# Shift and scale of four layer norms as columns on transposed tiles, and stores moved from the first block to the Mamba block

## The diff under test

The shift and the scale (plus one) are held as columns, one value for each feature on its partition, in `mcol`. For the first norm TensorE makes these columns directly, by products with the weights as the stationary side; for the other three norms it transposes slices of the modulation rows. Transposed tiles are scaled and shifted by VectorE out of the bank into a fp32 buffer, from which both halves are made. The row passes of VectorE and GpSimd and the broadcast loads of shift and scale go, except in the MoE of layer 0, where VectorE makes the full rows after the norm. The gate rows of layer 0 and the zeros of the expert slots are stored from the Mamba block, and the modulation products of layer 1 are made there.

```diff
+        mcol = const[:, C_IOTA + P // 2:C_IOTA + P].rearrange("p (n r k b) -> p n r k b", n=4, r=2, k=KD)
...
-        def norm_dve(dve, n, meanwhile=None, later=None):
+        def norm_tmp(n, j):
+            if n == 1:
+                return norm_oe[j % 2]
+            return h[:, 2 * j:2 * j + 2].rearrange("p a d -> p (a d)")
+
+        def norm_dve(dve, n, banks, meanwhile=None, later=None):
...
-            dve.wait_ge(ld_ss, 16 * (n + 1))
-            for t in range(NT):
-                dve.wait_ge(norm_x, n * NT + t + 1)
-                nc.vector.tensor_tensor(h[:, t, :], h[:, t, :], mod[:, t // 2, D:2 * D], ALU.mult).then_inc(norm_chain, 1)
-
-        def norm_pool(pool, n):
-            pool.wait_ge(ld_ss, 16 * (n + 1))
-            for t in range(NT):
-                pool.wait_ge(norm_chain, n * NC + 2 * NT + 3 + t + 1)
-                nc.gpsimd.tensor_tensor(h[:, t, :], h[:, t, :], mod[:, t // 2, 0:D], ALU.add).then_inc(norm_h, 1)
-
-        def norm_dve_lo(dve, n, banks):
-            for j in range(NT // 2):
+            def rest(j):
                 dve.wait_ge(norm_hi, n * NT // 2 + j + 1)
                 cols = slice(2 * j * P, (2 * j + 2) * P)
-                nc.vector.tensor_tensor(hT_lo[:, :, cols], banks[j % 2][:, :].rearrange("p (k t) -> p k t", k=KD),
+                nc.vector.tensor_tensor(hT_lo[:, :, cols], norm_tmp(n, j).rearrange("p (k t) -> p k t", k=KD),
                                         hT_hi[:, :, cols].bitcast(F32), ALU.subtract).then_inc(norm_hT, 1)
+            for j in range(NT // 2):
+                dve.wait_ge(norm_tr, n * NT // 2 + j + 1)
+                if j >= 2 and n == 1:
+                    dve.wait_ge(norm_hT, n * NT // 2 + j - 1)
+                for k in range(KD):
+                    nc.vector.tensor_scalar(norm_tmp(n, j)[:, k * 2 * P:(k + 1) * 2 * P], banks[j % 2][:, k * 2 * P:(k + 1) * 2 * P],
+                                            mcol[:, n, 1, k, j:j + 1], mcol[:, n, 0, k, j:j + 1],
+                                            ALU.mult, ALU.add).then_inc(norm_full, 1)
+                if j:
+                    rest(j - 1)
+            rest(NT // 2 - 1)
...
         def norm_pe(pe, n, banks):
             for j in range(NT // 2):
-                pe.wait_ge(norm_h, n * NT + 2 * j + 2)
+                pe.wait_ge(norm_x, n * NT + 2 * j + 2)
+                if n == 0 and j == 1:
+                    pe.wait_ge(mod_chain, 2)
                 if j >= 2:
-                    pe.wait_ge(norm_hT, n * NT // 2 + j - 1)
+                    pe.wait_ge(norm_full, n * NT + 2 * (j - 1))
...
-        def norm_act_copy(act, n, banks):
-            for j in range(NT // 2):
-                act.wait_ge(norm_tr, n * NT // 2 + j + 1)
-                nc.scalar.copy(hT_hi[:, :, 2 * j * P:(2 * j + 2) * P],
-                               banks[j % 2][:, :].rearrange("p (k t) -> p k t", k=KD)).then_inc(norm_hi, 1)
+        def norm_act_copy(act, n, j):
+            act.wait_ge(norm_full, n * NT + 2 * j + 2)
+            nc.scalar.copy(hT_hi[:, :, 2 * j * P:(2 * j + 2) * P],
+                           norm_tmp(n, j).rearrange("p (k t) -> p k t", k=KD)).then_inc(norm_hi, 1)
...
+        def mod_cols(dve):
+            dve.wait_ge(pe_mod, 1)
+            c = bank[1][:, 0:2 * KD * B].rearrange("p (r k b) -> p r k b", r=2, k=KD)
+            nc.vector.tensor_copy(mcol[:, 0, 0], c[:, 0]).then_inc(mod_chain, 1)
+            nc.vector.tensor_scalar(mcol[:, 0, 1], c[:, 1], 1.0, None, ALU.add).then_inc(mod_chain, 1)
...
 # block 1, SyncE
-                sp.wait_ge(mod_chain, 2)
-                sp.dma_start(rows[0, :, 0:2 * D], mrow[:, 0, 0:2 * D]).then_inc(st_mod, 16)
-                sp.wait_ge(st_mod, 16)
-                load_shift_scale(sp, 0)
-                sp.wait_ge(mod_chain, MC)
-                sp.dma_start(rows[0, :, 2 * D:6 * D], mrow[:, 0, 2 * D:6 * D]).then_inc(st_mod, 16)
-                sp.wait_ge(st_mod, 32)
-                load_gate(sp, 0)
-                sp.wait_ge(dve_zero, 1)
-                for th in range(2):
-                    sp.dma_start(x_slots[th * NT * P:(th + 1) * NT * P, :].rearrange("(t p) d -> p t d", p=P),
-                                 y_acc[:, :, :]).then_inc(st_zero, 16)
 # block 1, ScalarE
-                split_hi(act, 0)
...
-                norm_act_copy(act, 0, bank[0:2])
+                act.wait_ge(ld_a, 16 * NW)
+                for j, (raw, w) in enumerate(parts):
+                    norm_act_copy(act, 0, j)
+                    nc.scalar.copy(w[:, 0, 0], raw).then_inc(act_whi, 1)
 # block 1, TensorE
-                mod_products(0)
-                pe.wait_ge(ld_mod1, 16)
-                mod_products(1)
+                for r in range(2):
+                    for k in range(KD):
+                        c0 = (r * KD + k) * B
+                        for kk in range(KD):
+                            last = nc.tensor.matmul(bank[1][:, c0:c0 + B], wmod[:, 0, kk, r * D + k * P:r * D + (k + 1) * P],
+                                                    cs[:, kk * B:(kk + 1) * B], start=kk == 0, stop=kk == KD - 1)
+                last.then_inc(pe_mod, 1)
+                mod_products(0, (1, 2))
                 norm_pe(pe, 0, bank[0:2])
 # block 2, SyncE, ahead of the stores of the decays
+                sp.wait_ge(mod_chain, MC)
+                sp.dma_start(rows[0, :, 2 * D:6 * D], mrow[:, 0, 2 * D:6 * D]).then_inc(st_mod, 16)
+                sp.wait_ge(dve_zero, 1)
+                for th in range(2):
+                    sp.dma_start(x_slots[th * NT * P:(th + 1) * NT * P, :].rearrange("(t p) d -> p t d", p=P),
+                                 y_acc[:, :, :]).then_inc(st_zero, 16)
+                sp.wait_ge(st_mod, 16)
+                load_gate(sp, 0)
 # block 2, TensorE
+                pe.wait_ge(ld_mod1, 16)
+                mod_products(1, (0, 1, 2))
                 project(0, 0)
                 project(0, 1)
                 pe.wait_ge(dve_setup, 3)
...
                 pe.wait_ge(mod_chain, MC + 5)
+                for n in range(1, 4):
+                    for r in range(2):
+                        for k in range(KD):
+                            c0 = n % 2 * 3 * D + r * D + k * P
+                            o0 = (((n - 1) * 2 + r) * KD + k) * B
+                            last = nc.tensor.transpose(TB[:, o0:o0 + B], mrow[:, n // 2, c0:c0 + P], ident[0:B, 0:B])
+                last.then_inc(pe_mod, 1)
                 for i in range(STEPS):
...
+                    else:
+                        pe.wait_ge(mod_chain, 2 * MC + 1)
 # block 2, VectorE, ahead of the steps
+                dve.wait_ge(pe_mod, 4)
+                nc.vector.tensor_copy(mcol[:, 1:4].rearrange("p n r k b -> p (n r k b)"),
+                                      TB[:, 0:3 * 2 * KD * B]).then_inc(mod_chain, 1)
 # MoE of layer 0, VectorE, after its norm
+                dve.wait_ge(ld_ss, 16)
+                for t in range(NT):
+                    nc.vector.tensor_tensor(h[:, t, :], h[:, t, :], mod[:, t // 2, D:2 * D], ALU.mult).then_inc(norm_h, 1)
+                for t in range(NT):
+                    dve.wait_ge(norm_h, t + 1)
+                    nc.vector.tensor_tensor(h[:, t, :], h[:, t, :], mod[:, t // 2, 0:D], ALU.add).then_inc(norm_h, 1)
```

More of the change, by code:

```diff
@@ L122, in build @@
         norm_h = sem("norm_h")
+        norm_full = sem("norm_full")
         norm_tr = sem("norm_tr")
@@ L126, in build @@
         ld_ss, ld_gt = sem("ld_ss"), sem("ld_gt")
-        NC = 3 * NT + 3
+        NC = 2 * NT + 3
         def norm_stats(n, t):
             nc.vector.bn_stats(stats[:, t, :], x[:, t, :]).then_inc(norm_chain, 1)
-        def norm_dve(dve, n, meanwhile=None, later=None):
+        def norm_tmp(n, j):
[3 more added lines that the diff above has]
+        def norm_dve(dve, n, banks, meanwhile=None, later=None):
             n0 = n * NC
@@ L336, in build, with mod_products, mod_shift @@
         dtT_bank = bank[7]
-        def mod_shift(dve, layer):
-            row, b0 = mrow[:, layer], mod_bank[layer][0]
-            dve.wait_ge(pe_mod, 2 * layer + 1)
+        def mod_products(layer, parts_):
+            for n in parts_:
+                for k in range(KD):
+                    c0 = (layer * KD + k) * B
+                    last = nc.tensor.matmul(mod_bank[layer][n][0:B, :], cs[:, c0:c0 + B],
+                                            wmod[:, layer, k, n * 512:(n + 1) * 512], start=k == 0, stop=k == KD - 1)
+            last.then_inc(pe_mod, 1)
[4 more added lines that the diff above has]
+            nc.vector.tensor_scalar(mcol[:, 0, 1], c[:, 1], 1.0, None, ALU.add).then_inc(mod_chain, 1)
+        def mod_shift(dve):
+            row, b0 = mrow[:, 1], mod_bank[1][0]
+            dve.wait_ge(pe_mod, 3)
             nc.vector.tensor_copy(row[:, 0:D], b0[0:B, 0:D]).then_inc(mod_chain, 1)
@@ L347, in mod_rest @@
             row, (_, b1, b2) = mrow[:, layer], mod_bank[layer]
-            dve.wait_ge(pe_mod, 2 * layer + 2)
```

(47 more changed lines are left out.)

## The computation

```python
# for each of the two layers (L0: Mamba block and 16-expert MoE; L1: attention and 16-expert MoE)
mod = (_silu(c) @ wmod).reshape(B, 6, 1, -1)            # c: 4x256, wmod: 256x1536
sa, ca, ga, sb, cb, gb = (mod[:, i] for i in range(6))  # ga, gb are kept at least 0.25 from zero
h = _layernorm(x) * (1 + ca) + sa
x = x + ga * attn(h)
h = _layernorm(x) * (1 + cb) + sb
x = x + gb * ffn(h)
```

## Baseline

| | before |
|---|---|
| median of 3 executions | 1212.87 us (1211.25 to 1213.95) |
| profiled execution: its own time / its span | 1208.2 us / 1206.4 us |
| busy PE, PEld, DVE | 1032.3 us (86%), 856.3 us (71%), 767.1 us (64%) |
| busy ACT, POOL | 662.5 us (55%), 375.3 us (31%) |
| mean granted TensorE clock | 0.935 of full speed |
| DMA | 59.60 MB, 49 GB/s over the span |

### Its profile

How to read it: one execution, slowest core, us unless ns; L and a number is a source line. 1 busy time by engine, 2 the same in 40 slices (tenths; PEclk the granted TensorE clock), 3 DMA queues, 4 the chain that set the end, 5 groups by cost and what they waited for, 6 DMA issues and landing times. The chain is left out here.

```text
span 1206.4 us, 18971 instructions
## 1 busy us (share of the span) xinstructions
PE 1032.3 (86%) x6813; PEld 856.3 (71%) x6813; DVE 767.1 (64%) x1678; ACT 662.5 (55%) x1212; POOL 375.3 (31%) x337
## 2 busy tenths in 40 slices
PE   4468999999999999999999838694188997999997
PEld 1357887878878788788888625584176885788885
DVE  3886768676776768676776563011667996455555
ACT  3247686777777776777767533131247785322221
POOL 4413434435353363634535360503510001000002
PEclk9679999999999999999999959897588998899999
DMA  7220102001020020100000072272400002400001
GB/s 280 88 84 5 49 6 65 6 5 65 7 64 7 4 66 6 41 30 4 24 4 6 1 193 76 100 205 79 127 35 1 2 2 79 123 1 1 1 1 36
DMA packets 57368, 59.60 MB, mean 49 GB/s; under 512 B 5416, under 2 KB 49164, under 8 KB 57275
## 3 DMA queue, kind: packets, MB, share of 16 engines
q1 hardware_dynamic: 55739, 54.32, 14.9%
q0 software_dynamic: 1536, 4.07, 1.1%
HBM read 50.06 MB, written 8.44 MB: 48 GB/s over the span
## 5 line engine op out<-in xcount | busy, mean ns | idle before, releaser
L196 PE MATMUL bank<-hT_hi,halves 128*128 128x256 f32 (+3 forms) x820 | 272.4, 332 | 17.0 <-DVEq L867 9.9
L862 DVE SCALAR_TENSOR_TENSOR arena<-bank,arena 128x255 f32<-128x255 f32 (+2 forms) x576 | 232.7, 474 | 73.5 <-ACT arena L728 73.5
L197 PE MATMUL bank<-hT_lo,halves 128*128 128x256 f32 (+3 forms) x820 | 252.2, 308 | 0.0
L198 PE MATMUL bank<-hT_hi,halves 128*128 128x256 f32 (+3 forms) x820 | 252.1, 307 | 0.0
L196 PEld LDWEIGHTS bank<-hT_hi,halves 128*128 128x128 f32 (+2 forms) x820 | 153.9, 188 | 39.5 <-issue 18.1
L748 ACT ACTIVATE bank<-bank 128x512 f32<-128x512 f32 x192 | 108.5, 582 | 106.7 <-PE bank L624 106.2
L197 PEld LDWEIGHTS bank<-hT_lo,halves 128*128 128x128 f32 (+2 forms) x820 | 154.0, 188 | 11.3 <-issue 1.6
L198 PEld LDWEIGHTS bank<-hT_hi,halves 128*128 128x128 f32 (+2 forms) x820 | 153.6, 187 | 10.9 <-issue 2.3
L876 DVE TENSOR_TENSOR arena<-bank,arena 128x512 f32<-128x512 f32 x192 | 126.5, 687 | 23.7 <-ACT bank L748 16.3
L728 ACT ACTIVATE arena<-bank,arena 128x256 f32<-128x256 f32 x192 | 98.3, 564 | 56.3 <-PE bank L198 56.3
L653 PE MATMUL bank<-arena 128*128 128x256 f32 x512 | 123.0, 384 | 6.4 <-POOL arena L820 6.4
(11 more groups left out here) (268 smaller groups left out, 1843.0 us busy)
## 6 DMA issues: line engine op xcount, KB each, us to landing
arena<-in_L_attn_Wx SPq DMA_DIRECT2D x8, 512.0 KB, 3.7
arena<-in_L_attn_Wz SPq DMA_DIRECT2D x8, 512.0 KB, 4.9
arena<-in_L_attn_Wout SPq DMA_DIRECT2D x8, 512.0 KB, 4.1
mod<-mod_rows SPq DMA_DIRECT2D x4, 1024.0 KB, 5.3
arena<-in_L_wmod SPq DMA_DIRECT2D x2, 1536.0 KB, 10.3
arena<-in_L_ffn_w_gate SPq DMA_DIRECT2D x8, 352.0 KB
arena<-in_L_ffn_w_up SPq DMA_DIRECT2D x8, 352.0 KB
arena<-in_L_ffn_w_down SPq DMA_DIRECT2D x8, 352.0 KB
```

What stands on the lines that cost most here:

```text
L196: nc.tensor.matmul(out, left[0], right[0], start=first, stop=False)
L197: nc.tensor.matmul(out, left[0], right[1], start=False, stop=False)
L198: return nc.tensor.matmul(out, left[1], right[0], start=False, stop=last)
L862: nc.vector.scalar_tensor_tensor(out=acc[:, p_, m % 2, sh:], in0=pair_of(i, p_)[:, (m % 2) * S:(m % 2 + 1) * S - sh], scalar=conv_w[:, ct, ...
```

## Expected

The start was taken as bound by a chain, not an engine. Start 10.5, small transposes -1, MoE norm +1, attention norm +2 and last norm +2 sum to 14.5 us gained: 1198.5 us, range 1191 to 1206.

## On the chip

The edit saved 1.1% of the run time.

| | before | after |
|---|---|---|
| median of 4 executions | 1212.90 us (1211.25 to 1213.95) | 1198.48 us (1195.19 to 1201.39) |
| ratio | | 0.989, 95% interval 0.986 to 0.992 |
| profiled execution: time / span | 1208.2 / 1206.4 us | 1195.2 / 1193.4 us |

What follows compares the result with a forecast made beforehand.

Steps and rivals of the forecast that it cites:

- the last norm: At the last norm, the chain loses row passes and the last eight transposes leave the path, gaining some 2 us.
- the start: In block 1, the first norm no longer waits for the broadcast and the stores leave; the next block starts 10.5 us earlier.
- the moved products: Layer 1's modulation products, about 6 us, move to block 2, hidden in TensorE's 11.36 us idle before the cumulative sums.
- The small transposes: Twelve small transposes ahead of step 0 of the Mamba block are not hidden: about 1 us lost.
- The attention norm: At the attention norm, the chain loses row passes and the last eight transposes leave the path, gaining some 2 us.
- The MoE norm of layer 0: Gains some 2 us, half given back as VectorE makes full rows in 16 operations, about 7 us against 5.35 us idle.
- The reckoning for a slower kernel: Row operations cost 12 us, moved products and transposes 7 us: 19 against 15.5 us gained, about 1216 us; slower 0.04.

## Looking back

### Why the prediction was right, and where its steps were not

The predicted 1198.5 us and the measured 1198.48 us agree, but partly because errors cancelled: the last norm gave none of its 2 us, and 1.9 us came from a stretch in which the change leaves the code as it was. Below, the lead is how much earlier an operation starts than in the kernel before, both read from the profiled executions, and block 2 is the Mamba block behind the first.

**The main cause is the start.** The prediction said that the first norm waited for shift and scale to go through DRAM and back, that the next block would start 10.5 us earlier, and that it would stay so. It starts 10.12 us earlier (39.13 against 49.25 us), and the cumulative sums behind it 10.13 us earlier: 10 of the 13.0 us between the profiled executions. What makes up the 10.12 us depends on the order in which the parts are added, and runs give one such order. Moving only the stores took 3.35 us off (45.90 us). Moving the second layer's products as well, but keeping the round trip, took off nothing more (45.98 us). Columns beside the moved stores, with the products left in place, brought 42.54 us; columns and both moves 39.13 us. Against 45.98 us the columns are thus worth 6.85 us, and 3.41 us of these come only when the products are out of the way. With columns and products in place, putting the stores back costs 0.34 us (39.47 us), or 0.85 us against a second profiled execution of the same first block, behind which block 2 started at 38.62 us; these starts are good to about half a microsecond.

**The step on the moved products was half a step.** The prediction booked them as a cost that the wait ahead of the cumulative sums hides. Hidden they are: the wait shrank from 11.36 to 7.51 us, and the sums kept their lead. What it did not say is that they had to leave: put back in the first block, they fill TensorE up to 25.6 us, the transposes start at 25.64 instead of 20.99 us, and the next block starts 3.41 us later. A work item that stood in the shadow of a 9 us wait enters the path when the wait goes.

**The small transposes: right.** About 1 us was forecast for twelve of them ahead of the Mamba steps. They hold TensorE from 68.88 to 69.72 us, 0.84 us, and the lead falls from 9.65 us, at the store of the decays, to 8.86 us at the first step.

**The attention norm: right.** 2 us forecast; from the first normalised tile to the first rotation it took 15.20 us before and 13.17 us after. In four more executions with columns it took 13.31 to 13.45 us; what every one of them shows is that TensorE's first product comes 1.76 us or so sooner after the tile (9.16 against 10.92 us).

**The MoE norm of layer 0: the net was right, the reason was not.** It was to gain 2 us and give 1 us back, because VectorE now makes the full rows in 16 operations, about 7 us. The router's products do start 2.07 us earlier relative to the first tile (7.12 against 9.19 us), and 0.78 us is left at VectorE's first shared product. But the 16 operations took 5.5 us (8 in 2.76 us, twice), and VectorE still sat idle 0.63 us behind them, so they did not hold the path here. The rows there show TensorE instead: it waited 0.58 us for the second half of the norm, and its products of 512 columns then took 0.63 us each, against 0.39 us a few us later. In two other executions, where these products took 0.39 us, the row operations did hold the path, by about 0.25 us, and VectorE's first shared product came 14.74 and 14.75 us after the first tile (15.46 us here, 16.24 us before): the norm then gained 1.5 us. The reckoning for a slower kernel, 19 us lost against 15.5 us gained, had these operations at 12 us; it also took their price off the gain once already, so that its own terms give about 1215 us and not 1216 us.

**The last norm: wrong.** 2 us were forecast from the shorter chain and the eight transposes that leave the path; the lead went from 13.20 to 13.26 us. The wait that the forecast left out is VectorE's for ScalarE. Ahead of its first scaling VectorE makes the low half of the router's weights, and for it waits 4.92 us until ScalarE, behind eight normalised tiles and two weight copies, has made the high half. So the scaling begins 5.00 us after the first tile, where the other two norms behind the first block have 2.30 us. Before the change there was no such wait: the operation came behind the eight row multiplications, at 1025.15 us, when ScalarE had long made the high half. The load of the router's weights, issued only when the last block starts, is the next bound and not this one: in four executions of the same norm it let the transposes start between 3.07 and 3.79 us after the first tile, and the router's product came 9.13 or 9.14 us after it each time. With VectorE's operation moved behind the first low half nothing was gained either, but in that execution the load landed 4.36 us after the first tile instead of 3.03 us and the chain followed it. What both together would give was not measured.

**What the sum did not have.** In the first norm VectorE's subtraction collided with GpSimd. It took 2.45 us instead of 0.69 us; with GpSimd's split held back until the norm's end, the next block started another 2.07 us earlier, at 37.06 us (1.56 us against the second execution of the unchanged first block).

Behind the norm the first block also lost an overlap. From VectorE's last subtraction to the end of ScalarE's exponential it took 4.6 us before (41.37 to 46.01 us) and 7.8 us after (31.00 to 38.83 us): VectorE now makes the low half of the dt weights (L529) only behind the whole norm, and TensorE has waited 6.40 us for it when it starts the dt products at 31.26 us, whereas before it was made ahead of the first subtraction and the dt products began at 39.67 us, while two subtractions were still to come. The dt products also ran at the low clock to their end (0.63 us each), where before half of them took 0.39 us. No run moved that operation.

On the other side the profiled kernel gained 1.9 us between the MoE norm and the attention norm (lead 10.28 to 12.16 us), where the change leaves the code as it was; the runs show TensorE's clock to differ there, so this is not counted for the change. The sum of the parts as measured is 10.1 - 0.5 (between the sums and the store of the decays, 6.14 us against 5.66 us before, where TensorE's last passes took 0.63 us instead of 0.39 us) - 0.8 + 0.8 + 2.0 + 0.1 = 11.7 us, and the profiled executions lie 13.0 us apart: the rest is +0.6 us in the Mamba steps, +1.9 us just named, -1.0 us in the attention and -0.3 us in the last MoE, all where the code is the same.

That the medians differ by 14.4 us, as forecast, is within their spread of several us and is no proof of the terms: the hit on the total is in part luck.

### What to carry to other kernels

When a wait for a transfer is taken out of a chain, list what else is queued in front of each engine of that chain: products, weight loads and late DMAs that cost nothing in the wait's shadow bind next. Here clearing it away was worth 3.4 us in the first norm (the modulation products), and leaving it there cost the 2 us hoped for in the last one (the halves of the router's weights). Before moving a bank operand into SBUF for VectorE, look at what GpSimd does in the same stretch.

### What the runs showed of the hardware

**VectorE and GpSimd.** The same subtraction of 128x512 took 0.69 us alone and 2.45 us beside GpSimd's splits, when both inputs lay in SBUF; in the kernel before, with one input in a bank, it took 0.69 us or less beside the same splits (two in 1.27 us). Multiplications of 128x256 with two SBUF inputs took 6.06 us for 8 beside GpSimd's additions and 2.76 us for 8 without. Two SBUF inputs are not needed: an operation on 4x512 with a single one (L384) took 2.59 us beside a split and 0.42 us without. The Trainium skill, page "SBUF — State Buffer", section "SBUF: two separate sides", calls the port pair that the two engines share "an exclusive lock, not a bandwidth split": a GpSimd operation, or a VectorE operation with two SBUF inputs or in one of its two-port modes, holds it for the whole instruction if it starts first. The traces agree that the operations hold each other up, with 2.45 against 0.69 us; how long the pair is held they do not show.

**TensorE's clock after a norm.** In the 25 us that begin 20 us after the MoE norm's first tile, TensorE was about as busy in all runs (21.20 to 21.45 us), but its granted clock was not the same. The view of such a window: columns are window, length, busy us of PE, PEld, DVE, ACT and POOL with counts, granted clock (1.00 is 2.4 GHz, 0.50 is 1.2 GHz), DMA share, GB/s. First the kernel after, then the changed kernel with its stores back in block 1:

```profile
724.86:749.86 25.00, 21.41 (x96) 15.47 (x95) 8.09 (x29) 4.47 (x9) 5.15 (x5) 1.00 0.06 22
```

```profile
724.26:749.26 25.00, 21.45 (x61) 15.28 (x60) 5.41 (x24) 2.68 (x6) 0.31 (x1) 0.66 0.00 1
```

The code here is the same. At 1.00 GpSimd's scatter began 38.39 us after the first tile, at 0.66 it began 44.69 us after it, 6.3 us later. The five profiled executions with columns had 1.00, 0.93, 0.73, 0.73 and 0.66, the three without 0.93, 0.93 and 1.00. With columns, the way from this norm's first tile to that of the attention norm took 152.6 us at 1.00, 153.5 us at 0.93, 158.0 and 159.2 us at 0.73, and 160.9 us at 0.66; without them 154.9 to 155.8 us. So the profile of the kernel after, the fastest of its four executions, is also the one with the best clock here, and an untested rival stays: the denser start of the norm, with VectorE and TensorE waiting for each other in turn, may make the low clock likelier and so cost some of the gain. Whether it does, or whether it is chance, stays open: no run isolated it. The differences are of the size of the spread of 6 us between executions of the kernel after.
